# When the second pass' sums of activations are built in a Strassen-like down projection

## The diff under test

`build_forms(1, q)` for q from 0 to 11 ran at steps 8 to 19 of block 7, and for q from 12 to 19 at steps 0 to 7 of block 8. Now q of 0 and 1 run at steps 18 and 19 of block 7, and q from 2 to 19 at steps 0 to 17 of block 8, each two steps ahead of its use. The loads and their order are the same.

```diff
                 build_forms(0, q)
-            if (f == 7 and gr >= 8) or (f == 8 and gr < 8):
-                q = gr - 8 if f == 7 else 12 + gr
+            if (f == 7 and gr >= 18) or (f == 8 and gr < 18):
+                q = gr - 18 if f == 7 else 2 + gr
                 if q < 16:
                     ve.wait_ge(fl[(q // 2) % 4], 16 * (2 + q // 8 + (1 if (q // 2) % 4 == 3 else 0)))
                 else:
                     ve.wait_ge(fl[0], 80)
                 build_forms(1, q)
```

## What the kernel has to compute

```python
x = x + _layernorm(_L0_attn_ref(_layernorm(x), ...))
...
h = relu(hidden @ up_w) ** 2
shared_out = h @ down_w                      # 8192 -> 4096
moe_out = ((hidden @ fc1_w) @ expert_w) * sum(top2(hidden @ gate_w))
routed_out = moe_out @ fc2_w                 # 2048 -> 4096
ffn = _layernorm(shared_out + routed_out)
x = x + _layernorm(ffn)
```

## Where the time went without the edit

| | |
|---|---|
| time, median of 3 | 3349.78 us (3348.63 to 3352.35) |
| the profiled execution: time | 3355.02 us |
| its span, core 5 (the slowest; cores 3318.8 to 3353.9) | 3353.9 us |
| TensorE busy | 3136.0 us, 94% |
| VectorE busy | 1832.2 us, 55% |
| the stage's matmuls (L972) | x8960, 275 ns mean; idle before them 75.6 us, 75.4 of it for VectorE's L1581 |
| weight sums (L1578, first of three operations) | x320, from 2203.9 to 3283.2 us |
| builds of the second pass (L1566, second of three) | x20, from 2669.7 to 2749.9 us |
| `coefs(0)`, VectorE's small operations | from 2795.33 us; the next weight sum starts at 2802.89 us |
| longest wait of a build for `moesp`, cores 0, 1, 3, 5, 7 | 10.0, 5.8, 9.6, 9.5, 3.3 us |
| VectorE's waits for weights (`downw`, `downbf`), core 5, 2860 us to the end | 55.7 and 30.5 us |

### Its profile

The page is one execution under the profiler, slowest core; times in us unless marked ns, Lnnn a source line. Parts: engine busy times, 40 slices in busy tenths (PEclk is TensorE's granted clock), DMA queues, the critical chain, the costliest instruction groups (busy, mean ns, idle before and its releaser), DMA issues.

```text
span 3353.9 us, 51737 instructions; the slowest of 8 cores (3318.8 to 3353.9 us)
## 1 busy us (share of the span) xinstructions
PE 3136.0 (94%) x19494; PEld 1858.3 (55%) x19494; DVE 1832.2 (55%) x2954; ACT 747.7 (22%) x1527; POOL 403.0 (12%) x762
## 2 busy tenths in 40 slices
PE   4899999999989999999999999999999978889993
PEld 2444444444434444444444444468888867778881
DVE  6433333332536643145444444467777787677887
ACT  5200000003536210023222222211211211112223
POOL 0111111111100101011111111111111111111110
PEclk8899999999999899999999999999999999999995
DMA  6899999999697567867676777779988878999985
GB/s 202 122 133 134 133 134 134 133 134 145 91 184 271 122 108 118 149 117 139 119 136 118 141 132 137 144 213 180 188 187 188 220 226 189 185 203 213 234 260 213
DMA packets 157728, 547.52 MB, mean 163 GB/s; under 512 B 18465, under 2 KB 46913, under 8 KB 150082
## 3 DMA queue, kind: packets, MB, share of 16 engines
q0 software_dynamic: 102208, 404.90, 68.1%
q1 hardware_dynamic: 47210, 127.01, 11.7%
q10 hardware_dynamic: 8064, 12.30, 1.8%
HBM read 786.44 MB, written 110.12 MB: 267 GB/s over the span
## 4 chain that ended last, share of the span: by engine, by line
PE 81%; DMA 12%; DVE 3%; issue 2%; ACT 1%; DVEq 0%; SPq 0%; ACTq 0%; POOL 0%; POOLq 0%
PE ps L734 28%; PE ps L972 21%; PE ps L832 20%; PE ps L899 3%; PE ps L943 2%; DMA out<-pool 2%; DMA pool<-usp 2%; PE ps L666 2%; DMA pool<-downw 2%; DMA moesp<-pool 1%; DMA pool<-projw 1%; DMA pool<-downbf 1%; DMA pool<-hupsp 1%; PE ps L723 1%; ACT pool L1031 1%
## 5 line engine op out<-in xcount | busy, mean ns | idle before, releaser
L972 PE MATMUL ps<-pool 128*128 128x256 bf16 x8960 | 1003.5, 275 | 75.6 <-DVE pool L1581 75.4
L972 PEld LDWEIGHTS ps<-pool 128*128 128x128 bf16 x8960 | 882.7, 99 | 196.4 <-issue 85.6
L734 PE MATMUL ps<-pool 128*128 128x512 bf16 x4368 | 943.7, 379 | 0.9 <-DVE pool L1455 0.8
L734 PEld LDWEIGHTS ps<-pool 128*128 128x128 bf16 x4368 | 427.2, 98 | 516.4 <-issue 2.3
L832 PE MATMUL ps<-pool 128*128 128x512 bf16 x3072 | 666.0, 380 | 1.0 <-ACT pool L1031 1.0
L832 PEld LDWEIGHTS ps<-pool 128*128 128x128 bf16 x3072 | 301.2, 98 | 365.5 <-issue 5.0
L1578 DVE TENSOR_TENSOR pool<-pool 128x1024 bf16<-128x1024 bf16 x320 | 220.5, 689 | 225.8 <-PE ps L972 110.0
L1290 DVE TENSOR_TENSOR pool<-pool 128x2048 bf16<-128x2048 bf16 x48 | 58.8, 1225 | 379.7 <-DMA pool<-wconv 379.7
L1581 DVE TENSOR_TENSOR pool<-pool 128x1024 bf16<-128x1024 bf16 x320 | 218.8, 684 | 0.1
L1142 ACT ACTIVATE pool<-ps 128x512 f32<-128x512 f32 x156 | 93.1, 597 | 544.1 <-PE ps L734 543.3
L635 POOL DMA_DIRECT2D pool<-downbf x200 | 105.6, 528 | 580.3 <-PE ps L972 536.8
(11 more groups left out here) (213 smaller groups left out, 2465.7 us busy)
## 6 DMA issues: line engine op xcount, KB each, us to landing
pool<-downbf POOLq DMA_DIRECT2D x200, 512.0 KB, 7.7
pool<-wconv POOLq DMA_DIRECT2D x144, 512.0 KB, 8.0
pool<-upw POOLq DMA_DIRECT2D x128, 512.0 KB, 8.2
pool<-downw POOLq DMA_DIRECT2D x120, 512.0 KB, 9.2
downbf<-downw POOLq DMA_DIRECT2D x100, 512.0 KB, 11.5
pool<-xpad SPq DMA_DIRECT2D x16, 2048.0 KB, 10.7
pool<-fc1w POOLq DMA_DIRECT2D x32, 512.0 KB, 9.8
x2sp<-pool SPq DMA_DIRECT2D x8, 2048.0 KB, 14.9
```

The source lines that it names most:

```text
L734: it = te.matmul(pbf[pair_bank(j, i)], w[:, k * 128 : (k + 1) * 128], x[:, k * 512 : (k + 1) * 512], start=(k == 0), stop=(k == 15))
L972: it = te.matmul(pbf[down_bank(f, i)][:, p * 256 : (p + 1) * 256], dfm7[:, 2 * gr + a, fi, p * 128 : (p + 1) * 128], b[:, a, bi], start=(g ...
```

## A guess before measuring

The prediction took TensorE to be paced by VectorE during the builds (3.69 us a step against 2.98). Terms of minus 13, minus 4, plus 3, plus 4 and plus 2 summed to minus 8 us: 3342 us, from 3331 to 3351.

## On the chip

Change in run time: -0.35%.

| | before | after |
|---|---|---|
| time, median of 7 runs each | 3354.74 us | 3344.16 us |
| ratio of the undisturbed runs, 95% interval | | 0.9965 (0.9953 to 0.9976) |
| the profiled execution: time; span | 3355.02; 3353.9 us | 3339.79; 3338.7 us |
| TensorE idle before the stage's matmuls (L972) | 75.6 us | 58.1 us |

The ratio is 12 us of 3350 (8 to 16). The medians hold two runs of after in which one die ran at a lower clock; the ratio leaves them out. In the profiled executions, the slowest core is core 5 before and core 0 after.

What follows compares the result with a forecast made beforehand.

Steps and rivals of the forecast that it cites:

- The clock behind the wait: Block 8, step 16's build: its 9.5 us wait for late activations leaves, with the low clock (0.66) behind it; 13 us lost there.
- The builds themselves give nothing back: Build window, moved ten steps later: all 20 builds stay, excess of about 0.7 us a step less VectorE's lead; no gain.
- The small operations at block 9: At 2790 to 2810 us: 7 us of small operations paid in full, 8.6 us weight wait eased; minus 4 us.
- The DMA in the old block's second half: Block 7's second half at full pace while new activations load needs more from the DMA than before; plus 3 us.
- Given back in the later blocks: Later blocks wait for DMA so often that part of the head start is lost there; plus 4 us.
- Another core may set the end: Another core had only 3.3 us of the wait and may set the end; plus 2 us.
- the two allowances for DMA: Plus 3 us for block 7's second half at full pace, plus 4 us for DMA waits in the later blocks.
- The feared outcome: VectorE without lead at the small operations, DMA starving TensorE: 13 us gained, 7 and 10 paid, 3354 us.

## Review

### Why the prediction was right, and where its terms were off

**The main cause.** The change makes the kernel 0.35% faster (0.24 to 0.47%), 12 us, because VectorE no longer waits, in the middle of the 20 builds of the second pass' activation sums, for the last activations of that pass. These are loaded only when block 7, the first pass' last, is done; block 8 is the second pass' first. In the kernel before, VectorE stood 9.5 us for them on the slowest core (3.3 to 13.0 on the eight cores, 9.3 on the mean) and TensorE 10.10 us; after, no core has that wait. Two runs show it from both sides. With only the last four builds moved behind the landing, blocks 7 and 8 took 130.2 us on the mean instead of 142.4 (131.5 with the whole change), and from block 7 on the four cores that ended last took 623.7 us, as with the whole change (624.9; before 638.1). The measured time of that variant, 0.998 of before (0.9946 to 1.0015), is too uncertain to confirm or deny it. With the whole change and that one wait put back, block 8 took 15.3 us more and the gain was gone (ratio to before 1.0015, 0.9986 to 1.0044).

**The clock behind the wait.** The forecast counted 13 us for the stretch, the wait and the slow restart together, from the slowest core (core 5). The trace of the kernel before has the restart (windows on the slowest core; after the length: busy time and count of TensorE, weight loads, VectorE, ScalarE, GpSimd, then granted clock, DMA share, GB/s):

```profile
2737.00:2742.00 5.00, 0.00 (x0) 0.00 (x0) 3.73 (x8) 0.00 (x0) 0.00 (x0) 0.50 0.01 2
2742.00:2747.00 5.00, 4.70 (x23) 3.38 (x24) 5.00 (x11) 0.00 (x0) 0.53 (x1) 0.50 0.00 0
2747.00:2752.00 5.00, 5.00 (x42) 4.26 (x41) 5.00 (x10) 0.00 (x0) 0.53 (x1) 0.88 0.37 116
```

TensorE stood idle, the clock went to 0.50, that is 1.2 of 2.4 GHz, and with work again it ran 23 and 42 matmuls in 5 us where 47 fit: 29 too few, 3 us. For the core it was read from, the 13 us was right: its blocks 7 and 8 fell from 144.2 us to the 131.5 us of the kernel after, by 12.7. Other cores had shorter waits. The fall was 10.9 us on the mean of the eight, and 9.2 on the four cores that ended last and set the time (the late cores below), whose waits were 3.3 to 9.6 us. With only the last four builds moved the mean fell by 12.2 us, 2.9 more than the wait of 9.3, which agrees with the 3 us of the restart; the rest of the change gave 1.3 us of that back, since its builds cost more (9.3 against 8.0 us, below).

The Trainium skill, page "TensorE: Matmul & The Clock Gate", section "What's actually happening", says that the gate knows two rates, half for an idle array and full for a busy one. The trace agrees: 0.50 in the idle window of 2737 us and in the one after it, where work is back, and the 0.88 of the window of 2747 us reads as a mix of the two.

**The builds themselves give nothing back: right.** The forecast was that moving the 20 builds leaves their cost, 3.69 us a step against 2.98, except for the lead that VectorE brings. Block 8 after is 70.4 us against the 61.1 of blocks 1 to 7, 9.3 us for 18 steps. Without the wait, the 16 builds in the old place and four behind a pause cost 8.0 us in the two blocks (130.2 against 122.2). One size was off: the forecast gave a build 1.8 us, the sum of its three durations, but a build's operations start 0.60, 0.34 and 0.60 us apart, so it takes 1.5 us of VectorE's time; the 3.69 us of a step was not touched by that. The Trainium skill, page "VectorE: DVE Perf Modes", section "The perf-mode tier table", gives a bf16 `tensor_tensor` twice the basic rate as its highest and 1224 ns for 2048 elements. The trace of before agrees: 1225 ns for operations of 2048 elements in an earlier stage of the kernel.

**The small operations at block 9: direction as forecast, but not shown as a cause.** The forecast was that VectorE comes to them without lead and pays their 7 us in full, but that the 8.6 us wait for weights goes, minus 4 us in sum. The long wait for weights did go (at most 4.0 us on core 0 after). TensorE stood 4.39 and 4.22 us before (core 5) and 5.56 us after (core 0), so the small operations were not paid in full. Block 9 fell from 71.2 to 69.0 us on the mean, and by 3.6 us on the four late cores. But with the build window four steps earlier it stayed at 71.2 while the time was as after (0.9965, 0.9938 to 0.9991), so this term is inside the scatter of the cores.

**The DMA in the old block's second half, plus 3 us: wrong, it cost 0.** The forecast was that block 7 at full pace needs more from the DMA than before and is slowed by it. It took 61.1 us on all eight cores, the time of the blocks before it, where it had been 66.0. The DMA engines moved hardly more: 335 GB/s at a share of 1.00 on core 0, against 322 GB/s at 1.01 on core 5 before. What grew was the time from issue to landing of the late activations, from 18.3 to 27.2 us (median of their two loads, mean of the eight cores); they are now used long after it.

**Given back in the later blocks, plus 4 us: not there.** The last six blocks took 417.9 us on the mean before and 420.2 after, and 416.6 to 419.0 in the other three variants, more scatter than effect. On the four late cores it was 424.6 before and 424.2 after.

**Another core may set the end, plus 2 us: about right.** The slowest core had 9.5 us of the wait and another late one only 3.3. The late cores (1, 3, 5 and 7 before; 0, 3, 4 and 7 after) lost 9.2 us in blocks 7 and 8 on their mean and not 12.7, which is 3.5 us less, where the forecast allowed 2.

**The sum.** From block 7 on the late cores fell by 13.2 us (638.1 to 624.9): 9.2 in blocks 7 and 8, 3.6 in block 9, 0.4 behind it. The forecast of 8 us less had 13 less 2, then 4, then 3 and 4 given back to DMA. So it was short by some 4 us because the two allowances for DMA, 7 us in all, found nothing to pay for, while the gain in blocks 7 and 8 was some 2 us smaller than counted. These are single traces and the late cores are not the same ones in both, so the split is rougher than the ratio of the times. The feared outcome, in which DMA at the loading block eats the gain, did not come: no such loss appeared in any core.

### What to carry to other kernels

When an engine that paces another must also wait for a late load, move the use of the load and not the whole work: in the traces, four of 20 pieces moved gave the two blocks all that moving all 20 gave. Count extra work on a pacing engine by its excess over the paced one (here 3.69 against 2.98 us a step), less the lead; four builds after a pause of ten steps left TensorE its full pace (186 matmuls in 20 us). A busy DMA (share 1.00) was no cost by itself here: look whether a wait for it gets longer than the lead of its buffers.

### What the runs showed of the hardware that was not expected

- With the 16 DMA engines busy (share 1.00, 335 GB/s in a window of core 0) block 7 kept its 61.1 us, on all eight cores. The landing of the two 1 MB loads issued at its end grew: their median from issue, on the mean of the eight cores, was 18.3 and 17.8 us in the two kernels whose block 7 was slowed by builds, and 24.5 to 27.2 us in the three whose block 7 ran at full pace. Why is not shown.
- A hole of 10.1 us on TensorE cost 3 us more after its end, 23 and 42 matmuls in the two 5 us windows behind it (47 fit), clock 0.50 and 0.88. One of 18.3 us cost about the same: 24 and 45 matmuls, clock 0.50 and 0.95. In these two cases the price of the restart did not grow with the length of the hole.
- With the same instructions, cores of one program part into two groups about 20 us apart, and which cores are in the later one differs from run to run (1, 3, 5, 7 in one trace, 0, 3, 4, 7 in the other). In each of the five traces it is one core of each neighbouring pair (0 and 1, 2 and 3, 4 and 5, 6 and 7), and so it is in all 56 runs that went into the ratios with the span of each core on record, 12 to 29 us behind the other.
